# A two-stage attention kernel: the gate's lower weights multiplied ahead, fillers of self attention shifted, the first gate-up unit put ahead of the turn of O

### What is the reference?

```python
tokens = tokens + merge_heads(masked_attn(q, k, v, valid)) @ out_w.T + out_b
query = rmsnorm(tokens, sq_norm_w)
src = rmsnorm(seq_tokens, s_norm_w)
...
attended = merge_heads(masked_attn(cq, ck, cv, svalid)) @ mha_out_w.T + mha_out_b
update = attended * valid_rows
gate = jax.nn.sigmoid(jnp.concatenate([tokens, update], axis=-1) @ gate_w.T + gate_b)
tokens = tokens + gate * update
h = rmsnorm(tokens, ffn_norm_w)
g, val = jnp.split(h @ gu_w.T + gu_b, 2, axis=-1)
return tokens + jax.nn.silu(g) * val @ down_w.T + down_b
```

### What was edited?

The gate's lower half takes w_mout times w_gate, multiplied once ahead of the loop, and reads OT (already scaled by the row's validity) in place of the turned update; the bias is multiplied in the same way, and per batch VectorE adds it to the gate's bias (bgv). The turn of the update and its copy are gone. Keys and values, the gate's steps and the turn of X3 take other places among the fillers of self attention; between the attentions, gate-up unit 0 comes ahead of the turn of O, and units 1 to 3 each one place earlier.

```diff
 def attended_T(b, a, bank):
-    nc.scalar.activation(OT[:], ps[bank], ACT.Copy).then_inc(OT_ok, 1)
+    nc.scalar.activation(OT[:].rearrange("p t c -> p (t c)"), ps[bank], ACT.Copy,
+                         scale=vrow[:, bass.ds(b, 1)] if a else 1.0).then_inc(OT_ok, 1)
...
-def update_T(b):
-    act.wait_ge(updT_ps, b + 1)
-    nc.scalar.activation(updT[:], ps[FILL], ACT.Copy).then_inc(updT_ok, 1)
+def update_weights_T():
+    act.wait_ge(moT_ps, 1)
+    nc.scalar.activation(moutT[:].rearrange("p t l -> p (t l)"), ps[0], ACT.Copy)
+    nc.scalar.activation(boutT[:].rearrange("p t l -> p (t l)"), ps[3][:, 0:NT * P],
+                         ACT.Copy).then_inc(moT_ok, 1)
+
+def update_weights():
+    act.wait_ge(mg_ps, 1)
+    nc.scalar.activation(w_gate[:, 2:4, :].rearrange("p t l -> p (t l)"), ps[0], ACT.Copy)
+    nc.scalar.activation(b_mg[:], ps[3][:, 0:L], ACT.Copy).then_inc(mg_ok, 1)
...
-        xT_ = tok1T if kt < 2 else updT
+        xT_ = tok1T if kt < 2 else OT
...
 if (where, g) == ("first pair", 0) and tail:
+    keys_and_values(n, 0, (3,)).then_inc(kv_ps, 1)
     pe.wait_ge(upd_ok, at(b, 2, 2))
-    turn(FILL, upd, updT_ps)
-    keys_and_values(n, 0, (3,)).then_inc(kv_ps, 1)
+    gate(b, 0, (0,))
 if (where, g) == ("second pair", 0) and tail:
-    pe.wait_ge(updT_ok, b + 1)
-    gate(b, 0, (0, 1, 2))
+    gate(b, 0, (1, 2, 3))
 if (where, g) == ("turned", 1) and tail:
-    gate(b, 0, (3,))
+    gate(b, 1, (0,))
 if (where, g) == ("second pair", 1) and tail:
-    gate(b, 1, (0, 1, 2))
+    gate(b, 1, (1, 2))
...
 if (where, g) == ("second pair", 2) and tail:
     pe.wait_ge(z_ok, at(b, 2, 2))
-    keys_and_values(n, 1, (0, 1, 2))
+    keys_and_values(n, 1, (0, 1))
 if (where, g) == ("turned", 3) and tail:
+    keys_and_values(n, 1, (2,))
+if (where, g) == ("second pair", 3) and tail:
     keys_and_values(n, 1, (3,)).then_inc(kv_ps, 1)
+if where == "last values" and tail:
+    turn(5, X3, X3T_ps, ready=(X3_ok, b))
...
 def between_attentions(n, tail=True):
     b = n - 1
+    pe.wait_ge(kv_ok, at(n, 2, 2))
     if tail:
-        turn(5, X3, X3T_ps, ready=(X3_ok, b))
+        pe.wait_ge(fold_ok, 2)
+        gate_up(b, 0, GU_BANKS[0])
     pe.wait_ge(O_ok, at(n, NG, 4))
     turn(4, O, OT_ps)
...
-    pe.wait_ge(kv_ok, at(n, 2, 2))
     if tail:
-        pe.wait_ge(fold_ok, 2)
-        gate_up(b, 0, GU_BANKS[0])
+        gate_up(b, 1, GU_BANKS[1])
     pe.wait_ge(OT_ok, at(n, 2, 1))
     for tt in range(NT):
         project(OUT_BANKS[tt], 0, tt, OT, w_out, 0, L).then_inc(att_ps, 1)
...
+    pe.wait_ge(srcT_ok, n + 2)
     if tail:
-        gate_up(b, 1, GU_BANKS[1])
+        gate_up(b, 2, GU_BANKS[2])
     turn(5, tok1, tok1T_ps, ready=(tok1_ok, n))
...
-    pe.wait_ge(srcT_ok, n + 2)
     if tail:
-        gate_up(b, 2, GU_BANKS[2])
+        gate_up(b, 3, GU_BANKS[3])
     pe.wait_ge(tok1T_ok, n + 1)
     for tt in range(NT):
         project(QUERY_BANKS[tt], 0, tt, tok1T, w_min, 0, L).then_inc(cq_ps, 1)
     if tail:
-        gate_up(b, 3, GU_BANKS[3])
         pe.wait_ge(hid_ok, at(b, MT, 1))
         gate_up(b, 4, GU_BANKS[4])
...
 # TensorE, ahead of the loop
+for kt in range(NT):
+    for ft in range(NT):
+        nc.tensor.transpose(ps[0][:, ft * L + kt * P:ft * L + (kt + 1) * P],
+                            w_mout[:, kt, ft * P:(ft + 1) * P], eye[:])
+for ft in range(NT):
+    m = nc.tensor.transpose(ps[3][:, ft * P:(ft + 1) * P], b_mout[:, ft * P:(ft + 1) * P], eye[:])
+m.then_inc(moT_ps, 1)
...
-keep_clock(0, 4)
+pe.wait_ge(moT_ok, 1)
+for kt in range(NT):
+    for ft in range(NT):
+        nc.tensor.matmul(ps[0][:, kt * L:(kt + 1) * L], moutT[:, ft, kt * P:(kt + 1) * P],
+                         w_gate[:, 2 + ft, :], start=(ft == 0), stop=(ft == NT - 1))
...
+m.then_inc(mg_ps, 1)
+pe.wait_ge(mg_ok, 1)
...
 # TensorE, last batch
-down(E_ - 1, range(7, 9), DOWN_BANK)
+down(E_ - 1, range(7, 11), DOWN_BANK)
...
-turn(FILL, upd, updT_ps)
-down(E_ - 1, range(11, 13), DOWN_BANK)
-pe.wait_ge(updT_ok, E_ + 1)
 gate(E_, 0, range(4))
...
 # VectorE
-nc.vector.scalar_tensor_tensor(out=upd[:, tt, :], in0=ps[FILL][:, tt * L:(tt + 1) * L],
-                               scalar=vrow[:, bass.ds(b, 1)], in1=mobv[:], op0=ALU.mult, op1=ALU.add)
+nc.vector.tensor_tensor(upd[:, tt, :], ps[FILL][:, tt * L:(tt + 1) * L], mobv[:], ALU.add)
...
 def bias_of_update(b):
     nc.vector.tensor_scalar(mobv[:], b_mout[:], vrow[:, bass.ds(b, 1)], None, ALU.mult)
+    nc.vector.scalar_tensor_tensor(out=bgv[:], in0=b_mg[:], scalar=vrow[:, bass.ds(b, 1)], in1=b_gate[:],
+                                   op0=ALU.mult, op1=ALU.add).then_inc(mobv_ok, 1)
...
 gate_tokens(b)
+divide(n, 0, 2)
 kv_out(n, 1)
-divide(n, 0, 2)
```

More of the change, by code:

```diff
@@ L828, in build @@
             tok1T = sb2("tok1T", [P, NT, C])
-            updT = sb2("updT", [P, NT, C])
+            moutT = sb2("moutT", [P, NT, L])
+            boutT = sb2("boutT", [P, NT, P])
+            b_mg = sb2("b_mg", [P, L])
+            bgv = sb2("bgv", [P, L])
             upd = sb2("upd", [P, NT, L])
@@ L878, in build @@
             cq_ps, cq_ok = sem2("cq_ps"), sem2("cq_ok")
-            upd_ps, upd_ok, updT_ps, updT_ok = sem2("upd_ps"), sem2("upd_ok"), sem2("updT_ps"), sem2("updT_ok")
+            upd_ps, upd_ok = sem2("upd_ps"), sem2("upd_ok")
+            moT_ps, moT_ok, mg_ps, mg_ok = sem2("moT_ps"), sem2("moT_ok"), sem2("mg_ps"), sem2("mg_ok")
             gate_ps, z_ok, zt_ok, tok2_ok = sem2("gate_ps"), sem2("z_ok"), sem2("zt_ok"), sem2("tok2_ok")
@@ L1171, in self_attention @@
                     exponents(n, 0, 0, 0)
-                    if tail:
-                        update_T(b)
                     exponents(n, 0, 0, 1)
@@ L1234, in _ @@
                 f_.then_inc(fold_ok, 1)
+                update_weights_T()
                 softmax_kernels(0)
@@ L1239, in _ @@
                 first_norm_T(0)
+                update_weights()
                 self_attention(0, tail=False)
@@ L1250, in _ @@
                 attended_T(B - 1, 1, FILL)
-                update_T(B - 1)
                 gate_tanh(B - 1)
@@ L1588, in cross_attention @@
                         down(f, range(5, 7), DOWN_BANK)
+                for kt in range(NT):
[5 more added lines that the diff above has]
+                m.then_inc(moT_ps, 1)
                 pe.wait_ge(src_in, 16)
                 turn(SRC_BANK, src, srcT_ps)
-                keep_clock(0, 6)
+                keep_clock(4, 6)
                 pe.wait_ge(srcT_ok, 1)
@@ L1596, in _ @@
                     keys_and_values(0, tt, range(4)).then_inc(kv_ps, 1)
-                keep_clock(0, 12)
+                keep_clock(4, 12)
                 pe.wait_ge(X1_ok, 1)
                 turn(X_BANK, X, X1T_ps)
-                keep_clock(0, 2)
+                keep_clock(4, 2)
                 pe.wait_ge(X1T_ok, 1)
@@ L1608, in _ @@
                 v_.then_inc(qkv_ps, 1)
-                keep_clock(0, 4)
+                pe.wait_ge(moT_ok, 1)
[3 more added lines that the diff above has]
+                                         w_gate[:, 2 + ft, :], start=(ft == 0), stop=(ft == NT - 1))
+                for ft in range(NT):
+                    m = nc.tensor.matmul(ps[3][:, 0:L], boutT[:, ft, :], w_gate[:, 2 + ft, :], start=(ft == 0),
+                                         stop=(ft == NT - 1))
+                m.then_inc(mg_ps, 1)
+                pe.wait_ge(mg_ok, 1)
                 self_attention(0, tail=False, rest=False)
@@ L1628, in _ @@
                 m.then_inc(upd_ps, 1)
-                down(E_ - 1, range(9, 11), DOWN_BANK)
+                down(E_ - 1, range(11, 13), DOWN_BANK)
                 pe.wait_ge(upd_ok, at(E_, 2, 2))
-                turn(FILL, upd, updT_ps)
-                down(E_ - 1, range(11, 13), DOWN_BANK)
-                pe.wait_ge(updT_ok, E_ + 1)
                 gate(E_, 0, range(4))
@@ L1806, in update @@
                     for tt in range(NT):
-                        nc.vector.scalar_tensor_tensor(out=upd[:, tt, :], in0=ps[FILL][:, tt * L:(tt + 1) * L],
-                                                       scalar=vrow[:, bass.ds(b, 1)], in1=mobv[:],
-                                                       op0=ALU.mult, op1=ALU.add).then_inc(upd_ok, 1)
+                        nc.vector.tensor_tensor(upd[:, tt, :], ps[FILL][:, tt * L:(tt + 1) * L], mobv[:],
+                                                ALU.add).then_inc(upd_ok, 1)
                 def gate_sum(b):
@@ L1814, in gate_sum @@
                     for tt in range(NT):
-                        nc.vector.tensor_tensor(z[:, tt, :], ps[FILL][:, tt * L:(tt + 1) * L], b_gate[:],
+                        nc.vector.tensor_tensor(z[:, tt, :], ps[FILL][:, tt * L:(tt + 1) * L], bgv[:],
                                                 ALU.add).then_inc(z_ok, 1)
@@ L1833, in bias_of_update @@
                 def bias_of_update(b):
-                    nc.vector.tensor_scalar(mobv[:], b_mout[:], vrow[:, bass.ds(b, 1)], None, ALU.mult).then_inc(mobv_ok, 1)
```

(4 more changed lines are left out.)

### What did one profiled run look like?

How to read it: one execution, slowest core, us unless ns; L and a number is a source line. 1 busy time by engine, 2 the same in 40 slices (tenths; PEclk the granted TensorE clock), 3 DMA queues, 4 the chain that set the end, 5 groups by cost and what they waited for, 6 DMA issues and landing times.

```text
span 1630.6 us, 34224 instructions
## 1 busy us (share of the span) xinstructions
PE 1556.0 (95%) x12266; PEld 1103.6 (68%) x12266; DVE 1192.0 (73%) x2881; ACT 849.9 (52%) x1597; POOL 285.7 (18%) x463
## 2 busy tenths in 40 slices
PE   7999998999999999999999999999999999999988
PEld 6677766566666666666666666666666666666666
DVE  6799977777676767676767677767676777767653
ACT  5788863445454545454545454545445454545452
POOL 4677842101010101010101010101010000001010
PEclk9999999999999999999999999999999999999999
DMA  8344432201010101010101010101010101010100
GB/s 274 144 191 182 191 157 97 63 16 45 24 46 23 45 13 54 10 58 10 58 10 51 16 51 16 51 14 54 6 61 6 61 6 61 6 61 6 61 1 13
DMA packets 39714, 94.35 MB, mean 58 GB/s; under 512 B 4928, under 2 KB 20704, under 8 KB 39424
## 3 DMA queue, kind: packets, MB, share of 16 engines
q1 hardware_dynamic: 37152, 86.59, 15.4%
q0 software_dynamic: 2176, 7.22, 1.2%
q10 hardware_dynamic: 352, 0.09, 0.0%
HBM read 56.14 MB, written 37.75 MB: 58 GB/s over the span
## 4 chain that ended last, share of the span: by engine, by line
PE 69%; ACT 10%; DVE 4%; issue 2%; ACTq 0%; POOL 0%; DVEq 0%; POOLq 0%
PE bank L1299 17%; PE bank L1374 14%; PE bank L1279 13%; ACT Pt L1097 8%; PE bank L1385 6%; PE bank L1294 4%; PE bank L1393 4%; PE bank L1363 2%; PE bank L1322 2%; PE bank L1354 2%; PE bank L1288 2%; PE bank L1272 2%; ACT QKT L1085 1%; DVE dead L1677 1%; ACT th L1157 0%
## 5 line engine op out<-in xcount | busy, mean ns | idle before, releaser
L1097 ACT ACTIVATE Pt<-bank 128x1024 f32<-128x1024 f32 x256 | 262.0, 1024 | 229.4 <-PE bank L1299 229.4
L1299 PE MATMUL bank<-QKT 32*128 32x256 f32 x2048 | 289.9, 400 | 20.8 <-ACT Pt L1097 1.6
L1294 PE MATMUL bank<-QKT 32*128 32x256 f32 x2048 | 269.8, 400 | 2.5 <-ACT QKT L1085 2.5
L1299 PEld LDWEIGHTS bank<-QKT 32*128 32x128 f32 x2048 | 175.3, 184 | 141.9 <-ACT Pt L1097 66.8
L1374 PE MATMUL bank<-X3T,w_gu 128*128 128x256 f32 x1024 | 251.2, 384 | 0.7 <-ACT X3T L1150 0.7
L1374 PEld LDWEIGHTS bank<-X3T,w_gu 128*128 128x128 f32 x1024 | 186.4, 191 | 28.1 <-DVE VP L1743 4.6
L1767 DVE TENSOR_REDUCE QS<-bank 128x4 f32<-128x1024 f32 x128 | 155.2, 1223 | 52.5 <-PE bank L1294 50.9
L1767 DVE TENSOR_REDUCE QX<-bank 128x4 f32<-128x1024 f32 x128 | 153.8, 1221 | 47.6 <-PE bank L1294 46.8
L1011 POOL TENSOR_TENSOR rstd<-mse,mhalf 128x1 f32<-128x1 f32 x32 | 18.9, 606 | 906.9 <-DVE mse L1830 906.9
L1294 PEld LDWEIGHTS bank<-QKT 32*128 32x128 f32 x2048 | 165.1, 184 | 16.8 <-issue 10.4
L1090 ACT ACTIVATE QKT<-bank 128x256 f32<-128x256 f32 x128 | 49.1, 384 | 238.6 <-PE bank L1322 238.6
(11 more groups left out here) (272 smaller groups left out, 2750.1 us busy)
## 6 DMA issues: line engine op xcount, KB each, us to landing
o<-stored SPq DMA_DIRECT2D x68, 512.0 KB, 3.3
stored<-o SPq DMA_DIRECT2D x64, 512.0 KB, 2.6
src<-in_fside SPq DMA_DIRECT2D x17, 256.0 KB, 2.7
X<-in_x SPq DMA_DIRECT2D x16, 256.0 KB, 6.3
out_dram<-res SPq DMA_DIRECT2D x15, 256.0 KB, 2.2
qrow<-in_cond SPq DMA_DIRECT2D x17, 128.0 KB, 3.4
w_gu<-in_gu_wT POOLq DMA_DIRECT2D x1, 2048.0 KB, 12.9
w_down<-in_down_wT POOLq DMA_DIRECT2D x1, 1024.0 KB, 14.3
```

The costliest lines, as they stand in the source:

```text
L1097: nc.scalar.activation(Pt[:, g % 2, 2 * pair:2 * pair + 2].rearrange("p j t c -> p (j t c)"), psum[:, 4 * 512:6 * 512], ACT.Exp).then_inc( ...
L1294: return nc.tensor.matmul(ps[j][:, qt * C:(qt + 1) * C], QKT[j * HP:(j + 1) * HP, g, qt * P:(qt + 1) * P], QKT[j * HP:(j + 1) * HP, g, C:2 ...
L1299: return nc.tensor.matmul(ps[4 + j % 2][:, kt * C:(kt + 1) * C], QKT[j * HP:(j + 1) * HP, g, C + kt * P:C + (kt + 1) * P], QKT[j * HP:(j + ...
```

### What were the times without the change?

| what | value |
|---|---|
| median of three runs | 1633.54 us |
| the profiled execution, its span | 1632.55 us, 1630.6 us |
| TensorE busy | 1556.0 us (95%) |
| VectorE busy | 1192.0 us (73%) |
| ScalarE busy | 849.9 us (52%) |
| one batch of the loop (the same first turned values at 793.48 and 876.72 us) | 83.24 us |

### What happened to the run time?

The kernel now needs 1.5% more time.

The changed kernel takes 1657.57 us, the median of four runs (1655.64 to 1659.08), against 1633.05 us before, the median of four with the profiled one (1631.9 to 1633.83): the ratio is 1.015, 95% interval 1.0133 to 1.0168. The profiled execution is the fastest of the four, 1655.64 us with a span of 1653.7 us, so the traces show 23.1 of the 24.5 us.

What follows compares the result with a forecast made beforehand. TensorE, busy 95%, was taken to run level with VectorE and ScalarE where the change acts. +1.2 us a batch times 15 gives +18, setup adds 1.5 to 2, the last batch returns 1: 1652 us, range 1637 to 1657.

Steps and rivals of the forecast that it cites:

- slower, through VectorE's chain: Between the attentions, a late out projection delays VectorE's normalising and X, then ScalarE's copies; slower by over 0.2%: chance 0.82.
- Out projection 1.6 us later: Between the attentions: unit 0, the turn of O and unit 1 precede it, so it starts near 881.8 instead of 880.18.
- the 0.5 us by which X3T came earlier: Between the attentions: X3T, formerly held 0.47 us by the turn of X3, and gate-up unit 0 start about 0.5 us earlier.
- First scores 1.4 us later: End of the stretch between attentions: scores already wait 0.16 us for the heads' copies, so they start about 1.4 us later.
- 0.2 us a batch back in self attention: Self attention: removing the update's turn (0.49 us) and its copy saves only some 0.2 us, as shorter fillers meet waits.
- Sum: Whole kernel: +1.4 less 0.2 is +1.2 us a batch, times 15, +18 us, with setup and last batch added.
- the setup: Ahead of the loop: products replacing clock-keeping, then a wait for the copy, add 1.5 to 2 us.
- the rest of the last batch: End of the kernel: the last batch gives back 1 us.

### Why was the prediction right in its mechanism and short in its size?

The main cause: with unit 0 ahead of the turn of O and units 1 to 3 each one place earlier, the out projection starts 1.58 us later after self attention, and the next first scores start 1.57 us later, 15 times. With only this order put back the changed kernel took 1632.04 us instead of 1657.57; with only this order moved, the kernel before took 1667.63 instead of 1633.59.

- **Forecast: slower, through VectorE's chain.** Right. The prediction followed the late out projection through the additions, normalising, X, gated unit 2, ScalarE's unit 4, XT and the heads' copies. In the trace VectorE's wait for the out projection grew from 1.94 to 3.52 us, and each of these starts some 1.6 us later. Moving VectorE's normalising ahead of the additions and X ahead of the query, with TensorE's order as changed, gave 13.7 of the 24.5 us back (1643.84). The Trainium skill's page "PSUM — Partial Sum Buffer", section "Engine vs sequencer instructions", states that the queues of ScalarE, VectorE and GpSimd are strict FIFO. The trace agrees: VectorE stood idle 3.52 us in front of an addition that was not ready, with the normalising behind it, which ran 3.6 us ahead of that addition once it was moved there.
- **Out projection 1.6 us later.** Right: 1.58, with some luck. Its parts were read from rows of the kernel before: unit 0, the turn of O and unit 1 ahead of it, less the 0.5 us by which X3T came earlier. They add up to 1.68; X3T came 0.59 earlier, which makes up for it.
- **First scores 1.4 us later: the step that failed.** 1.57 measured. The 1.4 is the shift of 1.6 less the 0.16 us that the first scores already waited. That wait showed the opposite of slack: TensorE was waiting for ScalarE's copies already, so no part of a delay in them is hidden there. Nor was there slack further up: gated unit 2 ended 0.10 us ahead of ScalarE's unit 4 before and after, and the shift came through whole. Over 15 stretches this is 2.6 us.
- **0.2 us a batch back in self attention.** Half of that: 0.10, or 1.5 us over the kernel. A step of the gate took the place of the removed turn of the update (0.49 us), and the shorter fillers further on met VectorE's reductions: a turn of the maxima starts 0.06 us after its reduction, before 0.17, and a step of 0.43 us less ahead of it brought it forward by 0.11. With the old order between the attentions and the rest of the change kept, a batch was 0.21 us shorter and the kernel took 1632.04 against 1633.59 us, ratio 0.9991 (0.9979 to 1.0002): no gain clear of the noise.
- **Sum.** Forecast +1.2 us a batch, measured +1.48; times 15 that is 4 us short. The loop starts 1.2 us later (forecast 1.5 to 2 for the setup), which one execution each can't fix well, since kernels with the same setup differ there by up to 1.5 us. The first batch, whose stretch has no tail, cost 0.3 us, and the rest of the last batch gave 0.7 back (forecast 1). So the forecast of some +18.5 became +23.1 between the profiled executions, and the median (1657.57) is another 1.4 above that, because the profiled one was the fastest; it lies 0.6 us over the top of the range, 1657. The range had three quarters of its width on the low side, for a mechanism that was read well, and too little above it.
- **What stays open.** How much each of units 1 to 3 costs by its own place was not measured; together they cost 11.5 us on top of unit 0. Unit 0 alone ahead of the turn of O took 1646.11 us, with TensorE idle 0.63 us for X3T and 0.69 us for the copy of OT.

### What carries over to other kernels?

A filler put ahead of a producer can delay every engine whose next work stands behind that producer's result; before moving one, follow the result through the in-order programs of the other engines to where TensorE next waits. A wait already seen there means no slack at that last link, and must not be taken off the delay; whether the links before it have slack is read from their own rows, as here the 0.10 us between gated unit 2 and unit 4's activations. Removing work from a stretch where each turn waits for another engine's reduction buys at most the distance to that reduction, here 0.11 us of 0.43 for the turn and 0.06 for the scores behind it. And if a late result holds work that does not need it, moving that work ahead in its engine's program can take back a good part of the loss (here 13.7 us); putting the producer's order back took back all of it (25.5).

### What did the runs show that was not expected?

- TensorE's busy time rose by 1.1 us although the kernel after has fewer matmul records (12212 against 12266) and is 23.1 us longer: busy time of pipelined matmuls said nothing about this change. The Trainium skill, "Trainium Kernel Development and Optimization", section "Performance Expectations", calls matmul busy time a bad metric for the distance to the roofline and names the share of peak arithmetic and the weight loads' busy share instead; here the latter fell from 68% to 66%, probably in part because the turns removed took their loads with them, so the trace does not decide which measure is better. What told the loss was the length of one stretch and its waits.
- The chain that ended last broke down after the change; its line on the page is

```profile
issue 67%; PE 8%; POOL 5%; DVE 3%; ACT 2%; POOLq 0%; ACTq 0%; DVEq 0%
```

  where the kernel before had TensorE at 69%. TensorE did not sit for two thirds of the time: it is busy 94%. So this view could not be followed after the change, and the stretches and the timelines were read in its place.
- The copy of OT with a column as its scale takes 0.712 us in cross attention, where the kernel before, without the column, took 0.632 for the copy in the same place: 0.08 us more (0.09 in the last batch, 0.687 against 0.597). The same copy in self attention, without a column in either kernel, takes 0.597; why it is shorter there was not looked into. The Trainium skill, "ScalarE: Activation LUTs", section "What ACT_TABLE_LOAD costs", gives about 93 ns for each such pointer operand; the trace has 80 to 90. It costs this kernel nothing that can be seen: cross attention takes 37.23 us in both kernels.
